# Two products at once on half the rows for the riding feed forward, and the first group's gates turned early

## The chip, the cores and the metric

The kernel runs on one core of a Trainium2 chip. The metric is the device time of one execution in microseconds. Three runs of the kernel before gave 1400.72 to 1401.02 us, median 1400.82. A further execution was profiled; all rows below are of that one.

## The reference, cut to what matters

Three blocks follow one another on 64 sequences of 200 tokens with 64 features each.

1. Token tower: an embedding row per token plus a position row, a layer norm, then two layers. A layer filters each feature along the sequence (a product in the frequency domain), adds the input, normalises, and runs a feed forward `gelu(x @ d1_w + d1_b) @ d2_w + d2_b` from 64 to 256 to 64 features, with residual and layer norm.
2. Attention with 8 heads: `sigmoid(q k^T * 8) v`, an output product, a relu, and a residual.
3. Mixture of experts: 8 experts, each `gelu(xn @ W1 + b1) @ W2 + b2` from 64 to 256 to 64. The two best experts of a token are added with softmax weights (the gates). All eight experts are computed for all tokens here, and the gates of the other six are zero.

## The kernel before, in words

Tokens lie on 100 partitions; a tile is half a sequence (100 tokens by 64 features), so there are 128 tiles. A group is 8 tiles, 16 groups in all. Within a group, tiles go in pairs: 400 columns (`NC`), with the even tiles' 64 features on partitions 0 to 63 and the odd tiles' on 64 to 127. Each engine (TensorE `pe`, ScalarE `act`, VectorE `dve`, GpSimd `pool`, SyncE `sp`) runs an own instruction list in an order written out by hand, and semaphores bind them.

**Stages.** After the embedding and the first layer comes the second layer's filter. Its feed forward is done on its own for the first two groups only (`AHEAD = 2`). The other 14 ride along in the attention stage: while group g's attention runs (two pairs p, b = 0 and 1, eight heads each), the function `feed_forward(g, k)` of every engine does step k of the feed forward of group g + 2, where k counts the heads: `along` calls it with k = b * 8 + h, and with 16 + k for the group before. The steps that matter here:

- k = 7: VectorE scales the normalised rows (`x_XN`). k = 8: TensorE transposes them into the bank `PF`, ScalarE writes the affine result `fXT` (128 partitions by 400).
- k = 9, 10, 11, 12 (lines 1162 to 1169 and 1063 to 1067): the up product. Step i takes parity i // 2 of the tiles and half i % 2 of the 256 outputs. The weights `D1Z` have 128 rows, of which those of the other parity are zero. `halves` (line 1117) splits a product into two of 64 output columns each. The result is in `PF`, and ScalarE's Gelu writes it to `fG`. Each step waits for the Gelu of the step before, since they share the bank.
- k = 14: the down product into `PF`. k = 15: VectorE adds the residual. k = 16: transposes back.

The attention around it: `query(pair, b, h)` computes the queries of two heads into the bank `PTT` and waits until both heads of the pair before have been read out (`a_tlow`). ScalarE casts them to the high half (`query_high`, line 1052), VectorE writes the low half (`query_low`, line 901). `scores` multiplies them with the rows of the pair, ScalarE's tanh reads the scores, `mix` multiplies with the values (line 1208). ScalarE's `relu(p - 1)` comes at h = 1 behind the step of the feed forward; TensorE's `transpose_out(p - 1)` at h = 2 waits for it. On TensorE the heads go two at a time; behind `query` stand the scores of the first head, the values or transposes of that place, an `along`, the scores of the second head, the mixing of the two heads before, and a second `along`.

**The expert stage** goes over 16 groups with 8 experts each. TensorE: `up` (four products of a group, split in halves, high and low), then `down` of the expert before. For the next group, `transpose_in` comes at e = 0, `logits` at e = 1, and `turn_gates` (a product with the identity that turns the 64 gate columns) at e = 5. ScalarE: `gelu` four times an expert, `high` of the next group at e = 0. VectorE: `weigh` (the down result times the gates), `low`, the normalisation of the group after the next, `route` in three parts (line 1359 on: top two, softmax, the gates `m_WG`), and `gates_out`, the copy `m_WT` of the turned gates. SyncE stores `m_WT` to DRAM and loads it again, spread over the partitions, as `m_WBS` (the function `gates`); `weigh` waits for it.

Group 0 has no group before it: its gates are turned at e = 1 behind the logits of group 1. They go to the free columns of the bank `PT[1]`, in which the rows of group 1 are transposed and its logits lie. VectorE's `begin` routes group 0 and normalises group 1 before the loop (`squares(1, 1)` and `scale(1, 1)` are the last); ScalarE's `begin` squares group 1; `down(2)` waits for `weigh(0)`, since the two down banks alternate.

Of the kernel before, what the change touches and what calls it, by code (L numbers as in the profile page):

```python
# [14 lines left out]
HID = 64  # L15
# [67 lines left out]
def build(nc, x, emb, pos, ln0_w, ln0_b, cw, fln_w, fln_b, d1_w, d1_b, d2_w, d2_b, iln_w, iln_b,  # L83
# [16 lines left out]
    with ctx:  # L100
# [706 lines left out]
        with ExitStack() as st:  # L807
# [46 lines left out]
            def fed(g):  # L854

                return not isinstance(g, int) or 0 <= g < GROUPS - AHEAD

            def along(step, g, k):

                if fed(g):  # L860
                    step(g, k)
                if fed(g - 1):
                    step(g - 1, 2 * HEADS + k)
# [171 lines left out]
            def _(act):  # L1035
# [18 lines left out]
                def feed_forward(g, k):  # L1054
                    if k in (3, 18):
                        i = k // 18
                        act.wait_ge(sem(f"x_cen{i}"), g + 1)
                        nc.scalar.activation(fSQ[:, i], fCEN[:, i], ACT.Square, scale=HID ** -0.5).then_inc(sem(f"x_sq{i}"), 1)
                    if k == 8:
                        act.wait_ge(sem("x_xt"), g + 1)  # L1060
                        nc.scalar.activation(fXT[:], PF[:, 0:NC], ACT.Identity, bias=FB[:, L1:L1 + 1],
                                             scale=FW[:, L1:L1 + 1]).then_inc(sem("x_xt_sb"), 1)
                    if 9 <= k <= 12:
                        i = k - 9
                        act.wait_ge(sem("x_h"), 4 * g + i + 1)
                        nc.scalar.activation(fG[:, i, :], PF[:, 0:NC], ACT.Gelu,
                                             bias=D1B[:, L1, i % 2:i % 2 + 1]).then_inc(sem("x_g"), 1)

# [20 lines left out]
                def main(g):  # L1089
                    for b in range(2):  # L1090
                        p = 2 * g + b
                        nxt, nb = p + 1, 1 - b
                        for h in range(HEADS):
                            n = p * HEADS + h
                            if h < HEADS - 2 or exists(nxt):
                                query_high(p * (HEADS // 2) + h // 2 + 1, (h + 2) % HEADS)
                            tanh(n, h % 4)
                            if exists(nxt):
# [14 lines left out]
            def _(pe):  # L1113
# [38 lines left out]
                def feed_forward(g, k):  # L1152

                    if k == 8:
# [6 lines left out]
                        last.then_inc(sem("x_xt"), 1)  # L1161
                    if 9 <= k <= 12:
                        i = k - 9
                        if i == 0:
                            pe.wait_ge(sem("x_xt_sb"), g + 1)
                        else:
                            pe.wait_ge(sem("x_g"), 4 * g + i)
                        halves(PF[:, 0:NC], D1Z[:, L1, i // 2, i % 2 * P:(i % 2 + 1) * P], fXT[:], P,
                               start=True, stop=True).then_inc(sem("x_h"), 1)
                    if k == 14:  # L1170
# [55 lines left out]
                def main(g):  # L1226
                    for b in range(2):
                        p = 2 * g + b
                        nxt, nb = p + 1, 1 - b
                        for h in range(0, HEADS, 2):  # L1230
                            n, k = p * HEADS + h, b * HEADS + h
                            pair = p * (HEADS // 2) + h // 2 + 1
                            if h < HEADS - 2:
                                query(pair, b, h + 2)
                            elif exists(nxt):
                                query(pair, nb, 0)
                            scores(n, b, h)
                            if h == 0 and not first(p):
# [43 lines left out]
        with ExitStack() as st:  # L1282
# [17 lines left out]
            PH = [pb(st, f"m_PH{i}", [P, 512]) for i in range(4)]  # L1300
            PY = [pb(st, f"m_PY{i}", [P, 512]) for i in range(2)]
            out_v = out.rearrange("b (u s) h -> s (b u) h", u=2)
            block = st.enter_context(nc.Block())
# [49 lines left out]
            def _(dve):  # L1353
# [53 lines left out]
                def gates_out(g):  # L1407
                    dve.wait_ge(sem("m_wt_ps"), g + 1)
                    if not first(g):
                        dve.wait_ge(sem("m_gates_stored"), g * 16)  # L1410
                    nc.vector.tensor_copy(WT[:], PWT).then_inc(sem("m_wt"), 1)

# [21 lines left out]
                def begin():  # L1434
                    route(0, 0, 0)
                    route(0, 0, 1)
                    centre(1, 1)
                    route(0, 0, 2)
                    squares(1, 1)
                    scale(1, 1)  # L1440

                def main(g, b):
                    nxt, nb = g + 1, 1 - b
                    for e in range(EXPERTS):
# [3 lines left out]
                        if exists(nxt):  # L1448
                            if e == 1:
                                low(nxt, nb)  # L1450
                            if e == 1 and first(g):
                                gates_out(0)
                        if exists(g + 2):
# [58 lines left out]
            def _(act):  # L1512
# [14 lines left out]
                def main(g, b):  # L1527
                    for e in range(EXPERTS):
                        gelu(g * EXPERTS + e, e)
                        if exists(g + 1) and e == 0:  # L1530
                            high(g + 1, 1 - b)
# [5 lines left out]
            def _(pe):  # L1537
# [11 lines left out]
                def turn_gates(g):  # L1549
                    pe.wait_ge(sem("m_wg"), g + 1)  # L1550
                    nc.tensor.matmul(PWT, WG[:], EYE[0:S, 0:S], start=True, stop=True).then_inc(sem("m_wt_ps"), 1)  # L1551

# [28 lines left out]
                def main(g, b):  # L1581
                    nxt, nb = g + 1, 1 - b
                    for e in range(EXPERTS):
                        n = g * EXPERTS + e
                        for i in range(4):
                            up(n, e, b, i)
                        if e > 0:
                            down(n - 1, e - 1)
# [6 lines left out]
                        if exists(nxt):  # L1595
                            if e == 0:
                                transpose_in(nxt, nb)
                            if e == 1:
                                logits(nxt, nb)
                            if e == 1 and first(g):  # L1600
                                turn_gates(0)
                            if e == 5:
# [48 lines left out]
```

## Time and profile before

| | us |
|---|---|
| Runs, median of 3 | 1400.82 |
| Profiled execution | 1399.84 |
| Its span | 1398.0 |
| Busy: TensorE, VectorE, ScalarE, GpSimd | 1180.3, 903.6, 880.6, 551.8 |
| Attention stage, per group of 8 tiles | 38.28 |
| Expert stage, per group in the steady part | 24.50 |

How to read it: the span runs from the first to the last instruction on the core. Busy times are per engine, and engines work beside one another, so they don't add up to the span. The 40 slices of the page show TensorE above 0.9 busy from the 13th slice (the attention stage begins near 365 us) to the end (1398 us), but for one slice near 980 us, where the expert stage begins; the granted clock falls in that slice too. The first quarter of the span is the embedding, the filters and the first layer, and is not touched.

### The profile page before, as it was taken

The numbers are of one execution on the slowest core, as the hardware profiler recorded it, in microseconds if no ns is written. First come the engines' busy times: TensorE is split into PE (matmuls) and PEld (weight loads), VectorE is DVE, ScalarE is ACT, GpSimd is POOL, SyncE is SP. The second block draws the span as 40 slices with busy tenths as digits, with TensorE's granted clock in tenths as the row PEclk, the third lists the DMA queues.
The fourth block names the chain that finished last, engine by engine and source line by source line (L and its number), as shares of the span: only waits on it lengthen the run. The fifth ranks groups of instructions, "written<-read, shape, count | busy, mean of one in ns | idle before, by whom it ended". The sixth has DMA issues, their size and how long they took to land. (4 is left out here: it accounts for less than half of the span.)

```text
span 1398.0 us, 37231 instructions
## 1 busy us (share of the span) xinstructions
PE 1180.3 (84%) x14447; PEld 933.7 (67%) x14447; DVE 903.6 (65%) x1659; ACT 880.6 (63%) x1516; POOL 551.8 (39%) x612
## 2 busy tenths in 40 slices
PE   0041779977499999999999999999599999999998
PEld 0041754455277777777777777788368888888886
DVE  1358658944566777777666666765476767677662
ACT  2010027711277777777777777777478888888886
POOL 6778017941102222222111222211265565656553
PEclk9955789988699999999999999999799999999999
DMA  4631220011000000000000000000223242322322
GB/s 57 125 66 20 64 87 1 0 60 52 1 2 2 3 0 0 0 0 0 0 0 0 0 0 0 0 2 2 49 67 91 61 102 59 88 67 68 92 61 61
DMA packets 72371, 49.26 MB, mean 35 GB/s; under 512 B 38381, under 2 KB 70419, under 8 KB 72275
## 3 DMA queue, kind: packets, MB, share of 16 engines
q1 hardware_dynamic: 69103, 45.04, 13.3%
q0 software_dynamic: 3200, 3.28, 1.4%
q8 instruction: 47, 0.77, 0.2%
q14 instruction: 21, 0.17, 0.0%
HBM read 44.46 MB, written 3.84 MB: 35 GB/s over the span
## 5 line engine op out<-in xcount | busy, mean ns | idle before, releaser
L1521 ACT ACTIVATE m_G<-m_PH,B1S,SC 128x400 f32<-128x400 f32 x512 | 308.8, 685 | 44.0 <-PE m_PH L787 43.6
L1073 ACT ACTIVATE a_AT<-a_PS,SC 100x800 f32<-100x800 f32 x256 | 237.3, 927 | 49.3 <-PE a_PS L1120 45.0
L1567 PE MATMUL m_PY<-m_G,W2S 128*64 128x400 f32 x1024 | 211.0, 501 | 3.7 <-DVE m_YW L1419 3.4
L901 DVE TENSOR_TENSOR a_TS<-a_PTT,a_TS 64x400 f16<-64x400 f32 x256 | 146.4, 572 | 87.0 <-ACT a_TS L1052 83.0
L1120 PE MATMUL a_PS<-a_TS,a_H 128*64 128x200 f16 (+1 forms) x2048 | 200.0, 250 | 0.0
L1120 PE MATMUL a_PS<-a_TS,a_L 128*64 128x200 f16 (+1 forms) x2048 | 199.9, 250 | 0.0
L1208 PE MATMUL a_PO<-a_AT,a_U 100*64 100x200 f32 x2048 | 196.3, 332 | 0.0
L787 PE MATMUL m_PH<-m_H,W1S 128*64 128x400 f16 x1024 | 191.6, 335 | 0.5 <-ACT m_G L1521 0.3
L787 PE MATMUL m_PH<-m_L,W1S 128*64 128x400 f16 x1024 | 191.3, 334 | 0.0
L1052 ACT CAST a_TS<-a_PTT 64x400 f16<-64x400 f32 x256 | 123.9, 484 | 65.1 <-PE a_PTT L1120 61.9
L1487 POOL TENSOR_TENSOR m_ACC<-m_ACC,m_YW 128x400 f32<-128x400 f32 x112 | 116.0, 1036 | 120.5 <-DVE m_YW L1419 120.5
L1000 POOL TENSOR_TENSOR a_RS<-a_SS,EPS_L 100x4 f32<-100x4 f32 x32 | 6.5, 202 | 383.1 <-DVE a_SS L877 383.1
L1208 PEld LDWEIGHTS a_PO<-a_AT,a_U 100*64 100x64 f32 x2048 | 146.5, 137 | 14.1
L1419 DVE SCALAR_TENSOR_TENSOR m_YW<-m_PY,B2S,m_WBS 128x400 f32<-128x400 f32 x128 | 80.7, 631 | 84.5 <-PE m_PY L1567 63.6
L1120 PEld LDWEIGHTS a_PS<-a_TS,a_L 128*64 128x64 f16 (+1 forms) x2048 | 123.2, 104 | 17.4 <-issue 8.9
L1120 PEld LDWEIGHTS a_PS<-a_TS,a_H 128*64 128x64 f16 (+1 forms) x2048 | 122.8, 104 | 16.0 <-issue 7.7
L1567 PEld LDWEIGHTS m_PY<-m_G,W2S 128*64 128x64 f32 x1024 | 106.9, 137 | 38.1 <-issue 4.4
L893 DVE COPY a_U<-a_PU 100x512 f32<-100x512 f32 x128 | 88.3, 690 | 64.9 <-PE a_PU L1120 63.7
L286 POOL DMA_INDIRECT Z<-in_L_tok_item_emb_dram,IDX x100 | 107.5, 1075 | 33.9 <-issue 30.2
L787 PEld LDWEIGHTS m_PH<-m_H,W1S 128*64 128x64 f16 x1024 | 97.8, 110 | 15.1 <-ACT m_G L1521 2.3
L787 PEld LDWEIGHTS m_PH<-m_L,W1S 128*64 128x64 f16 x1024 | 98.8, 111 | 10.5 <-issue 5.1
L628 ACT ACTIVATE f_SQ<-f_CEN 100x512 f32<-100x512 f32 x36 | 21.2, 623 | 87.8 <-DVE f_CEN L567 87.8
(222 smaller groups left out, 2214.4 us busy)
## 6 DMA issues: line engine op xcount, KB each, us to landing
m_WBS<-turn_dram SPq DMA_DIRECT2D x128, 200.0 KB, 3.9
T<-kernels_dram SPq DMA_DIRECT2D x32, 312.5 KB
out_dram<-m_OUT SPq DMA_DIRECT2D x16, 200.0 KB
Z<-in_L_tok_item_emb_dram,IDX POOLq DMA_INDIRECT x100, 3.3
W1N<-in_L_ffn_W_dram SPq DMA_DIRECT2D x2, 512.0 KB
POS<-in_L_tok_pos_emb_dram SPq DMA_DIRECT2D x2, 350.0 KB
W1R<-in_L_ffn_W_dram SPq DMA_DIRECT2D x1, 512.0 KB
W2S<-in_L_ffn_W_dram SPq DMA_DIRECT2D x1, 512.0 KB
```

Source lines behind the costliest of these rows:

```text
L286: nc.gpsimd.indirect_dma_start(Z[:, t, :], None, emb, bass.IndirectOffsetOnAxis(ap=IDX[:, t:t + 1], axis=0)).then_inc(sem(f"gathered{t // ...
L787: last = nc.tensor.matmul(out[lo:hi], w[:, lo:hi], x, **flags)
L893: nc.vector.tensor_copy(U[b][:, i, :, :].rearrange("s h d -> s (h d)"), PU[0:S, :]).then_inc(sem("a_u_sb"), 1)
L901: nc.vector.tensor_tensor(ts[other, h % 2, :], PTT[own, 0:NC], ts[own, h % 2, :], ALU.subtract).then_inc(sem("a_tlow"), 1)
L1052: nc.scalar.copy(TS[h // 2 % 2][own, h % 2, :], PTT[own, 0:NC]).then_inc(sem("a_tcast"), 1)
L1073: nc.scalar.activation(AT[k][:], PS[k % 2][0:S, :, 0:NC], ACT.Tanh, scale=SC[0:S, 0:1]).then_inc(sem("a_tanh"), 1)
L1120: last = nc.tensor.matmul(out[lo:hi], w[:, lo:hi], x, **flags)
L1208: last = nc.tensor.matmul(PO[bb * HID:(bb + 1) * HID, 0:SEQ], U[b][:, 2 * bb + jc, h, :], AT[h % 4][:, bb, jc * SEQ:(jc + 1) * SEQ], start ...
L1419: nc.vector.scalar_tensor_tensor(YW[e % 2][:], PY[e % 2][:, 0:NC], B2S[:, e:e + 1], WBS[:, e, :], ALU.add, ALU.mult).then_inc(sem("m_yw"), 1)
L1487: nc.gpsimd.tensor_tensor(ACC[b][:], ACC[b][:], YW[e % 2][:], ALU.add).then_inc(sem("m_acc"), 1)
L1521: nc.scalar.activation(G[e % 2][:, k, c, :], PH[i][:, 0:NC], ACT.Gelu, bias=B1S[:, e, c:c + 1], scale=SC[:, 2:3]).then_inc(sem("m_gelu"), 1)
L1567: last = nc.tensor.matmul(PY[e % 2][k * HID:(k + 1) * HID, 0:NC], W2S[:, e, c, :], G[e % 2][:, k, c, :], start=(c == 0), stop=(c == 1))
```

## The change

In the attention stage:

- The up product takes two steps (k = 9 and 11) in place of four. A step takes half c of the 256 outputs for both parities: two products of 64 rows by 128 columns, without `halves`, on the rows of the own parity only; parity 0 goes to the bank `PTT`, parity 1 to `PF`. ScalarE reads both with two Gelus. TensorE now also waits until the queries in `PTT` have been read out.
- `postponed`: at b = 1 and h = 2 and 4, `query` comes behind the scores of the first head and waits for the Gelu that reads `PTT`; on ScalarE the cast comes behind the tanh of that head.

In the expert stage, for group 0 alone: the gates are turned at e = 1 between expert 1's up and expert 0's down, into free columns of `PY[1]`; their copy `gates_out(0)` stands in VectorE's `begin`, ahead of `squares(1, 1)`; `transpose_in` and `high` of group 1 come at e = 1 in place of 0.

```diff
+            def postponed(g, b, h):
+                return fed(g) and b == 1 and h in (2, 4)
...
-                    if 9 <= k <= 12:
-                        i = k - 9
-                        act.wait_ge(sem("x_h"), 4 * g + i + 1)
-                        nc.scalar.activation(fG[:, i, :], PF[:, 0:NC], ACT.Gelu,
-                                             bias=D1B[:, L1, i % 2:i % 2 + 1]).then_inc(sem("x_g"), 1)
+                    if k in (9, 11):
+                        c = (k - 9) // 2
+                        act.wait_ge(sem("x_h"), 2 * g + c + 1)
+                        for par, bank in enumerate((PTT, PF)):
+                            nc.scalar.activation(fG[:, 2 * par + c, :], bank[:, 0:NC], ACT.Gelu,
+                                                 bias=D1B[:, L1, c:c + 1]).then_inc(sem("x_g"), 1)
...
+                            if postponed(g, b, h):
+                                tanh(n, h % 4)
                             if h < HEADS - 2 or exists(nxt):
                                 query_high(p * (HEADS // 2) + h // 2 + 1, (h + 2) % HEADS)
-                            tanh(n, h % 4)
+                            if not postponed(g, b, h):
+                                tanh(n, h % 4)
...
-                    if 9 <= k <= 12:
-                        i = k - 9
-                        if i == 0:
+                    if k in (9, 11):
+                        c = (k - 9) // 2
+                        if c == 0:
                             pe.wait_ge(sem("x_xt_sb"), g + 1)
                         else:
-                            pe.wait_ge(sem("x_g"), 4 * g + i)
-                        halves(PF[:, 0:NC], D1Z[:, L1, i // 2, i % 2 * P:(i % 2 + 1) * P], fXT[:], P,
-                               start=True, stop=True).then_inc(sem("x_h"), 1)
+                            pe.wait_ge(sem("x_g"), 4 * g + 2)
+                        pe.wait_ge(sem("a_tlow"), 2 * ((2 * g + 1) * (HEADS // 2) + c + 2))
+                        for par, bank in enumerate((PTT, PF)):
+                            own = slice(par * HID, (par + 1) * HID)
+                            last = nc.tensor.matmul(bank[:, 0:NC], D1Z[own, L1, par, c * P:(c + 1) * P], fXT[own],
+                                                    start=True, stop=True)
+                        last.then_inc(sem("x_h"), 1)
...
+                            if postponed(g, b, h):
+                                scores(n, b, h)
+                                pe.wait_ge(sem("x_g"), 4 * g + h - 1)
                             if h < HEADS - 2:
                                 query(pair, b, h + 2)
                             elif exists(nxt):
                                 query(pair, nb, 0)
-                            scores(n, b, h)
+                            if not postponed(g, b, h):
+                                scores(n, b, h)
...
+            PWT0 = PY[1][0:EXPERTS * GT, NC:NC + S]
...
-                    nc.vector.tensor_copy(WT[:], PWT).then_inc(sem("m_wt"), 1)
+                    nc.vector.tensor_copy(WT[:], PWT0 if first(g) else PWT).then_inc(sem("m_wt"), 1)
...
                     route(0, 0, 2)
+                    gates_out(0)
                     squares(1, 1)
                     scale(1, 1)
...
-                            if e == 1 and first(g):
-                                gates_out(0)
...
-                        if exists(g + 1) and e == 0:
+                        if exists(g + 1) and e == (1 if first(g) else 0):
                             high(g + 1, 1 - b)
...
                             up(n, e, b, i)
+                        if e == 1 and first(g):
+                            turn_gates(0)
                         if e > 0:
                             down(n - 1, e - 1)
...
-                            if e == 0:
+                            if e == (1 if first(g) else 0):
                                 transpose_in(nxt, nb)
                             if e == 1:
                                 logits(nxt, nb)
-                            if e == 1 and first(g):
-                                turn_gates(0)
```

## Rows read from the trace of the kernel before

**Rows 1.** Windows: length, busy of PE, PEld, DVE, ACT, POOL, then PEclk, DMA share, GB/s

```profile
625.00:663.28 38.28, 37.08 (x560) 29.69 (x560) 26.85 (x48) 28.92 (x51) 8.62 (x10) 1.00 0.00 0
```

**Rows 2.** Order of time in one attention group: start, duration, engine, line, operation [idle before]

```profile
625.01 0.91 PE L1120 MATMUL x_PF<-EYE,x_XN 100*64 100x100 f32 x16 [0.82 <-DVE x_XN L929]
...
627.20 0.58 DVE L901 TENSOR_TENSOR a_TS<-a_PTT,a_TS 64x400 f16<-64x400 f32 x1 [0.25 <-ACT a_TS L1052]
627.79 0.84 PE L1120 MATMUL x_PF<-x_XT,D1Z 128*64 128x400 f32 x4
...
628.68 0.59 ACT L1066 ACTIVATE x_G<-x_PF,D1B 128x400 f32<-128x400 f32 x1 [0.26 <-PE x_PF L1120]
...
629.17 0.51 ACT L1081 ACTIVATE a_RO<-a_PO,a_CB,SC 128x200 f32<-128x200 f32 x1
...
629.74 0.65 PE L1120 MATMUL a_PU<-EYE,a_RO 128*64 128x128 f32 x8
629.95 0.93 ACT L1073 ACTIVATE a_AT<-a_PS,SC 100x800 f32<-100x800 f32 x1
...
631.68 1.53 PE L1208 MATMUL a_PO<-a_AT,a_U 100*64 100x200 f32 x16
...
633.04 0.85 PE L1120 MATMUL x_PF<-x_XT,D1Z 128*64 128x400 f32 x4
...
633.71 0.35 PE L1120 MATMUL a_PTT<-a_H,AS 128*64 128x400 f16 x2
...
637.04 0.49 ACT L1052 CAST a_TS<-a_PTT 64x400 f16<-64x400 f32 x1
...
638.58 0.35 PE L1120 MATMUL a_PTT<-a_H,AS 128*64 128x400 f16 x2
```

**Rows 3.** Order of time on TensorE, in the first layer and in the expert stage

```profile
248.24 1.56 PE L694 MATMUL f_PY<-f_G,D 128*64 128x400 f32 x8 [0.38 <-ACT f_G L643]
249.73 0.65 PE L703 MATMUL f_PR<-EYE,f_R 128*100 128x128 f32 x4
...
1024.93 1.51 PE L1567 MATMUL m_PY<-m_G,W2S 128*64 128x400 f32 x8
...
1026.27 1.54 PE L787 MATMUL m_PT<-EYE,m_XN 100*64 100x100 f32 x32
```

**Rows 4.** Windows as in rows 1: start of the expert stage, one steady group

```profile
982.50:991.90 9.40, 0.00 (x0) 0.00 (x0) 5.88 (x18) 2.93 (x5) 5.04 (x6) 0.50 0.00 0
991.90:998.00 6.10, 6.03 (x50) 4.49 (x52) 1.07 (x3) 3.05 (x6) 2.11 (x4) 0.50 0.01 3
...
1007.40:1027.65 20.25, 17.68 (x164) 9.40 (x165) 14.77 (x32) 12.47 (x21) 11.98 (x13) 1.00 0.41 99
1027.65:1052.15 24.50, 24.50 (x279) 19.46 (x277) 17.28 (x36) 20.62 (x35) 14.69 (x18) 1.00 0.31 80
```

**Rows 5.** Order of time at the start of the expert stage, all engines

```profile
986.20 2.40 ACT L1521 ACTIVATE m_G<-m_PH,B1S,SC 128x400 f32<-128x400 f32 x4
...
987.28 0.27 DVE L1404 TENSOR_TENSOR m_WG<-m_OH 100x64 f32<-100x64 f32 x1
...
990.69 1.23 DVE L728 TENSOR_TENSOR m_XN<-m_CEN,m_RS 100x1024 f32<-100x1024 f32 x1 [2.58 <-POOL m_RS L754]
...
991.97 2.94 PE L787 MATMUL m_PT<-EYE,m_XN 100*64 100x100 f32 x32 [9.49 <-DVE m_XN L728]
...
1000.22 0.25 DVE L1411 COPY m_WT<-m_PT 64x100 f32<-64x100 f32 x1 [3.68 <-PE m_PT L1551]
...
1006.72 0.63 DVE L1419 SCALAR_TENSOR_TENSOR m_YW<-m_PY,B2S,m_WBS 128x400 f32<-128x400 f32 x1 [6.25 <-DMA m_WBS<-turn_dram]
...
1007.41 1.56 PE L1567 MATMUL m_PY<-m_G,W2S 128*64 128x400 f32 x8 [3.17 <-DVE m_YW L1419]
...
1016.74 0.30 PE L1551 MATMUL m_PT<-EYE,m_WG 100*64 100x100 f32 x1 [1.87 <-DVE m_WG L1404]
```

More of the change, by code:

```diff
@@ L1550, in turn_gates @@
                     pe.wait_ge(sem("m_wg"), g + 1)
-                    nc.tensor.matmul(PWT, WG[:], EYE[0:S, 0:S], start=True, stop=True).then_inc(sem("m_wt_ps"), 1)
+                    nc.tensor.matmul(PWT0 if first(g) else PWT, WG[:], EYE[0:S, 0:S], start=True, stop=True).then_inc(sem("m_wt_ps"), 1)
                 def up(n, e, b, i):
```

## The prediction

> **What bounds the kernel now.** I read the busy shares per stretch first, then the order of time inside one attention group, then the start of the expert stage. A steady attention group lasts 38.28 us, and TensorE is busy for 37.08 of them at the full granted clock (1.00, its 2.4 GHz level) [rows 1]: the stage goes at TensorE's pace, and its only pause of size is the 0.82 us before the riding feed forward's transposes [rows 2]. There are 14 such groups. In the expert stage a steady group is 24.50 us with TensorE busy for 24.50 [rows 4]. Between the two lies the start of the expert stage, where TensorE does nothing for 9.4 us (busy 0.00), then works at 0.50 of the clock, its 1.2 GHz level; it waits again for 3.17 us at 1007.41, and the rest of group 0, 1007.40 to 1027.65, holds only 17.68 busy us in 20.25 [rows 4, 5]. The change touches both places. Everything behind a saved microsecond is TensorE at its limit, so what TensorE truly gains reaches the end undiminished.
>
> **Part one: the riding up products, 14 groups.** Before: four up steps a group, each two products of 128 rows by 64 columns (half of the rows zeros), run side by side: the step at 633.04 is followed by the next operation at 633.71, so 0.67 us a step, 2.7 us a group. After: two steps, each two products of 64 rows by 128 columns. As many columns stream per product (400), so a step costs 0.67 us if its two products run side by side as the column halves do. On paper that gives back 1.34 us a group, 18.7 us in all. I don't expect that, for two reasons.
>
> The first is the change of shape. In the first layer's feed forward the engine goes from pairs of half width to products of full width: eight 128*64 products from 248.24 to 249.73 take 1.49 us [rows 3]. Eight such products with the same width behind them take 1.34 us (1024.93 to 1026.27, in the expert stage) [rows 3]. So a switch costs about 0.15 us. Each new step has two of them, four a group: 0.6 us. I bound one switch by 0 and 0.3 us (twice the row, as the new kind also cannot have its weights loaded ahead) and take 0.15, so a new step holds TensorE for 0.97, roughly 1.0 us.
> By the Trainium skill (TensorEngine Tiling, Key Properties) changing the tiling mode drains the engine, while changing the tile within a mode does not. The row agrees in kind, with 0.15 us. Leave the rule aside and the switches cost nothing, which is the lower bound above; the walk below then gains 0.54 us a group instead of 0.25.
>
> The second is ScalarE. Two activations now follow one step, one behind the other, with relu of the pair before behind both, and the query product has to wait for the first of them, as it shares the bank. I walk through one group from 625.01, with the starts of rows 2 and their durations (gelu 0.59, or 0.49 to the next one behind it; relu 0.51; tanh 0.93; cast 0.49; low part 0.58; scores 0.68; two heads of mixing 1.36; query 0.33) and 0.05 us for a hand-over:
> - Up step 1: TensorE is free at 627.79, but the step now waits for the low part that ends at 627.78, so 627.84. With the switches it streams from 627.99 to 628.66 and has ended at 628.83.
> - ScalarE: gelus 628.88 and 629.37, relu from 629.86 to 630.37. Before, relu started at 629.17.
> - TensorE: scores 628.83 to 629.51, query 629.53 to 629.87 (the wait for the first gelu is nearly hidden), then the output transposes wait for relu until 630.43. Before they started at 629.74. With the constant behind them they take 0.55, so the second scores start at 630.98; before, 0.68 ahead of the mixing at 631.68, so 631.00. So the whole first half gains nothing: the 0.67 us of the dropped step and the old wait for relu (0.26) are spent as 0.3 on switches and 0.63 on waits, 0.56 of that for relu.
> - Mixing ends at 633.03. Up step 2 streams 633.20 to 633.87, ended at 634.04. Its wait for the low part of the second query of that pair (about 632.8) is met. Scores 634.04 to 634.73; gelu from 634.09 to 634.69; query at 634.74; transposes of the next pair at 635.08, 0.69 long, with no fourth step behind them; scores at 635.77 instead of 636.10: gain 0.34.
> - ScalarE is late by then: second gelu to 635.18, tanh to 636.0, cast to 636.4, the two high parts of the next pair (0.7 together) to 637.1, next cast 637.6, low part 637.7 to 638.27. The next query waits for that: 638.33 instead of 638.58.
> So 0.25 us a group, 3.5 us in all. Its bounds: switches free, 0.54 (7.6 us); switches at 0.3 us, the same walk ends 0.2 us late (a loss of 2.7 us). Behind this place ScalarE and VectorE are as far as they were relative to TensorE, so the pause of 0.82 us [rows 2] moves along and neither shrinks nor grows. ScalarE's and VectorE's amount of work is unchanged. The eight new weight loads of full width a group (four a step) lie beside the products; that is in the bound of a switch.
>
> **Part two: the start of the expert stage, once.** Before, TensorE stood still until XN of group 1 ended (990.69 + 1.23) because the transposes of group 1 stood ahead of expert 1's products; only then came gates 0: turned at 999.81, copied at 1000.22, and 6.50 us later (two DMA stages) the first weighing at 1006.72 [rows 5]. After:
> - ScalarE's first gelus are unchanged: 986.20 to 988.60, 0.6 each. Expert 1's four products follow at 986.85 and then one per 0.67 us at the low clock level (TensorE has been idle since 982.4, and rows 4 show 0.50 after such a stretch), to 989.5. Gates turned by 990.05, copied by 990.35 on VectorE, whose m_WG was ready at 987.55.
> - That copy starts 10.1 us earlier than at 1000.22, so the first weighing could run from 996.6.
> - The price: VectorE waits at this copy with the sums of group 1's squares behind it. They come when the copy ends instead of when m_WG ends, 2.8 us later, and with them the square root on GpSimd and XN: 993.6 to 994.8. Transposes of group 1 start at 994.85, 2.9 us later than before. Meanwhile TensorE does expert 0's down products until 992.5, then idles 2.3 us.
> - The transposes end at 996.2 (2.4 GHz) or 997.6 (1.2 GHz, the pace of 991.97). High and low parts of group 1 take 1.6 us as before, uncovered now (before, expert 1's products covered them). Logits end at 998.5 or 1000.0.
> - Then expert 2's up, expert 1's down, expert 3's up, then expert 2's down, which waited for the first weighing until 1007.41. No wait for weighing is left: VectorE reaches it by 1000.1. Three steps of 1.35 us at 2.4 GHz: 1002.6, a gain of 4.8. With the low level until about 1002: 1005.1, gain 2.3. With the low level for two steps more: 1006.7, gain 0.7. After pauses of 2.3 and 1.8 us I take the middle one.
> - Behind it: of the 20.25 us from there to the end of group 1's first transposes, the work is 12 steps of 1.35 and the turned gates, 16.6 us. The rest, 3.6 us, are waits that come from routing group 1 too late (1.87 us at 1016.74 the largest [rows 5], the others for weighing and for ScalarE's pace behind it). Routing of group 1 now starts near 1000.1 instead of 1007.27, some 5 us earlier relative to TensorE, so these go, all but 0.1: 3.5.
> Sum for part two 5.8 us, bounds 4.2 and 8.3.
>
> **Sum.** The profiled execution took 1399.84 us (span 1398.0), the median of the runs is 1400.82, one more. Less 3.5 and 5.8: 1390.5 by the profiled one, 1391.5 by the median. That is the forecast. About 0.2% (2.8 us) is what a measurement here can tell from no change.
>
> **Rivals.**
> 1. Row halves don't run side by side. No row shows two products on different row groups; every pair seen is of column halves. Then a step streams 1.33 us: walked through as above, first scores 0.65 late, query at the end 1.1 us late, a group costs 1.1 us more, 15.4 in all. With part two: 1410. It decides from the point where a step holds TensorE for more than about 1.15 us. Against it: the column halves pair well, and the two row halves have operands and banks of their own.
> By the Trainium skill (TensorE: Matmul & The Clock Gate, Part 3) products in distinct row groups run concurrently; no run here shows it yet. By it this rival falls; without it I would give it more.
> 2. Attention gives nothing or a little less than nothing: switches of 0.3 us, or relu later than walked. Part two stays: 1395 to 1398. For it: the walk's gain is small, and it hangs on two hand-overs.
> 3. Both go well: switches nearly free (7.6 us) and the clock back early (8.3 us): 1385.
> 4. Part two gives nothing, as XN of group 1 is 2.9 us later and the two uncovered pauses keep the clock low: 1397.3, less than 0.3% off. Against it: the 3.17 and 1.87 us waits hang on the gates and routing alone, and both come early.
>
> **How the numbers follow.** Forecast 0.55 (own range 1387 to 1395), rival 1 0.1, rival 2 0.15, rival 3 0.15, rival 4 0.05. The range 1385.5 to 1398 holds all but rival 1 and a bit of rival 3. Faster: the forecast, rival 3, nearly all of 2, and 4 by half, 0.86; same 0.03; slower 0.11.
>
> **What would show it.** In the changed kernel's profile: (a) the riding up products: 112 instructions of 64*128 in place of 224 of 128*64, and the two of a step starting within a few hundredths of a us; starts 0.67 us apart show rival 1. (b) A gap near 0.15 us on either side of such a step. (c) The attention group: 38.03 us; 37.7 means cheap switches, 38.5 rival 2. (d) A new wait of TensorE for relu, about 0.56 us a group, ahead of the output transposes. (e) At the start of the expert stage, expert 1's products begin some 7 us ahead of XN of group 1 instead of behind it and its transposes, the WT copy stands ahead of that XN instead of 8 us behind it, no wait for weighing or for turned gates in group 0, and a new one of about 2.3 us before group 1's transposes. The forecast is wrong if (a) or (e) fails.

## The result, and the profile after

| | before | after |
|---|---|---|
| Runs, median, us | 1400.77 (4 runs, 1399.15 to 1401.02) | 1392.26 (4 runs, 1391.44 to 1393.08) |
| Span of the profiled execution, us | 1398.0 | 1391.1 |

The ratio of after to before is 0.9936, with a 95% interval of 0.9924 to 0.9948, so the change makes the kernel faster by 7 to 11 us. The forecast was 1391.5.

The page of the changed kernel, busy time by engine and the granted clock in 40 slices:

```profile
PE 1174.3 (84%) x14335; PEld 921.7 (66%) x14335; DVE 903.0 (65%) x1659; ACT 876.3 (63%) x1516; POOL 552.1 (40%) x612
...
PEclk9999989988699999999999999999899999999999
```

TensorE has 112 instructions fewer than before and 6 us less busy time; VectorE has the same work. To see where the time went I cut the span into three at instructions that both kernels have. The first start is VectorE's first row sum of the attention stage (`a_SUM`), the second the clearing of a tile that opens the expert stage (`m_ZERO`), the last the start of the last output (`m_OUT`). After:

```profile
L874 DVE TENSOR_REDUCE a_SUM<-X x32: 405/409/421, 364.9 to 945.0; 100x4 f32 x24, 100x4 f32<-100x256 f32 x8
...
L1371 DVE MEMSET m_ZERO<- x1: 392/392/392, 979.0 to 979.0; 128x400 f32 x1
...
L1446 DVE TENSOR_TENSOR m_OUT<-X,m_PT x16: 680/686/689, 1029.7 to 1387.3; 100x512 f32<-100x512 f32 x16
```

The three numbers behind the colon are durations in ns (lowest, median, highest), then come the first and the last start in us. Before, the same three points lie at 362.1, 980.2 and 1394.2. So up to the attention stage the changed kernel took 2.8 us more (its instructions there are the same), the attention stage went from 618.1 to 614.1 us, and the expert stage from 414.0 to 408.3.

**The attention group.** One group after, as windows (the columns are those of [rows 1]), then in order of time (start, duration, engine, line, operation, idle before). Read it against [rows 2]; the place lies 1.10 us later in this trace.

```profile
626.11:664.11 38.00, 36.53 (x552) 28.87 (x552) 26.82 (x48) 28.65 (x51) 8.62 (x10) 1.00 0.00 0
```

```profile
626.11 0.91 PE L1128 MATMUL x_PF<-EYE,x_XN 100*64 100x100 f32 x16 [0.82 <-DVE x_XN L933]
...
627.53 1.53 PE L1220 MATMUL a_PO<-a_AT,a_U 100*64 100x200 f32 x16
...
628.99 0.60 PE L1179 MATMUL a_PTT<-x_XT,D1Z 64*128 64x400 f32 x1
629.00 0.60 PE L1179 MATMUL x_PF<-x_XT,D1Z 64*128 64x400 f32 x1
...
629.43 0.49 PE L1179 MATMUL a_PTT<-x_XT,D1Z 64*128 64x400 f32 x1
...
629.86 0.27 PE L1128 MATMUL a_PS<-a_TS,a_H 128*64 128x200 f16 x2
...
629.98 0.59 ACT L1071 ACTIVATE x_G<-a_PTT,D1B 128x400 f32<-128x400 f32 x1 [0.46 <-PE x_PF L1179]
...
630.95 0.52 ACT L1086 ACTIVATE a_RO<-a_PO,a_CB,SC 128x200 f32<-128x200 f32 x1
...
631.52 0.65 PE L1128 MATMUL a_PU<-EYE,a_RO 128*64 128x128 f32 x8 [0.37 <-ACT a_RO L1086]
...
632.76 1.54 PE L1220 MATMUL a_PO<-a_AT,a_U 100*64 100x200 f32 x16
...
634.23 0.60 PE L1179 MATMUL a_PTT<-x_XT,D1Z 64*128 64x400 f32 x1
...
635.11 0.27 PE L1128 MATMUL a_PS<-a_TS,a_H 128*64 128x200 f16 x2
...
639.40 0.36 PE L1128 MATMUL a_PTT<-a_H,AS 128*64 128x400 f16 x2
```

The two products of a step start 0.01 us apart: they run side by side. Each of them stands in the trace as two instructions, the passes of an fp32 product, here at 628.99 and 629.43. Step 1 holds TensorE for 0.97 us, not for the 0.67 that its products stream: the mixing from 627.53 streams for 1.36 us, to 628.89, and the next scores start at 629.86. Of the 0.30 us on top, 0.10 lie ahead of the step and 0.10 behind each pass (0.44 and 0.43 us from start to start, 0.33 by the stream). The output transposes then wait for relu (0.37 us of idle engine, 0.54 us counted from the end of the stream, as an ending product's last 0.17 us count as busy). The next query starts 639.40, which is 13.29 us behind the transposes, against 13.57 before: 0.28 us a group.

**The start of the expert stage.** First windows, then in order of time; it lies 1.11 us earlier than in [rows 5].

```profile
985.80:991.50 5.70, 5.65 (x26) 2.79 (x26) 1.43 (x5) 3.98 (x7) 1.29 (x4) 0.53 0.03 7
991.50:994.00 2.50, 0.23 (x6) 0.24 (x8) 1.23 (x1) 0.00 (x0) 2.42 (x2) 1.00 0.49 136
994.00:998.00 4.00, 2.33 (x46) 2.02 (x43) 1.40 (x3) 0.89 (x2) 1.81 (x4) 0.56 0.98 233
998.00:1001.00 3.00, 3.00 (x43) 2.84 (x40) 1.89 (x8) 1.46 (x3) 1.02 (x1) 0.50 0.56 122
...
1003.92:1020.70 16.78, 16.73 (x165) 11.45 (x163) 11.70 (x23) 14.19 (x25) 10.66 (x12) 1.00 0.29 72
```

```profile
985.81 0.54 PE L787 MATMUL m_PH<-m_H,W1S 128*64 128x400 f16 x2 [4.85 <-ACT m_G L1537]
...
989.05 0.25 DVE L1428 COPY m_WT<-m_PY 64x100 f32<-64x100 f32 x1 [2.60 <-PE m_PY L1567]
...
992.49 1.23 DVE L728 TENSOR_TENSOR m_XN<-m_CEN,m_RS 100x1024 f32<-100x1024 f32 x1 [2.59 <-POOL m_RS L754]
...
993.76 2.27 PE L787 MATMUL m_PT<-EYE,m_XN 100*64 100x100 f32 x32 [2.31 <-DVE m_XN L728]
...
997.71 0.21 PE L787 MATMUL m_PT<-WRS,m_H 128*64 128x8 f16 x2 [1.67 <-DVE m_L L735]
...
1003.92 1.57 PE L1583 MATMUL m_PY<-m_G,W2S 128*64 128x400 f32 x8
```

The 9.49 us pause has become two of 4.85 and 2.31, and a third of 1.67 ahead of the logits is new. Expert 2's down product, which waited for the first weighing, starts 24.9 us behind the clearing of the tile (979.0) against 27.2 (1007.41 less 980.2), without a wait: 2.3 us gained. From there to the end of the next transposes (1020.70, before 1027.65) nothing is idle any more: 16.73 busy us in 16.78, against 17.68 in 20.25 [rows 4]. That is another 3.5 us.

### The profile page after: what moved, and what is told of

It is laid out like the page before. It is cut to its first block and busy times, and to the rows that moved or that the text cites. A ratio compares the mean times of both kernels' runs of the same rounds, so it can differ in the third digit from the quotient of the medians.

```text
span 1391.1 us, 36991 instructions
## 1 busy us (share of the span) xinstructions
PE 1174.3 (84%) x14335; PEld 921.7 (66%) x14335; DVE 903.0 (65%) x1659; ACT 876.3 (63%) x1516; POOL 552.1 (40%) x612
## 5 line engine op out<-in xcount | busy, mean ns | idle before, releaser
L1128 PE MATMUL a_PS<-a_TS,a_H 128*36 128x200 f16 (+1 forms) x2048 | 200.2, 251 | 0.0
L1128 PE MATMUL a_PS<-a_TS,a_L 128*36 128x200 f16 (+1 forms) x2048 | 199.6, 250 | 0.0
L1128 PEld LDWEIGHTS a_PS<-a_TS,a_H 128*36 128x36 f16 (+1 forms) x2048 | 119.8, 104 | 25.7 <-issue 18.6
L1128 PEld LDWEIGHTS a_PS<-a_TS,a_L 128*36 128x36 f16 (+1 forms) x2048 | 121.3, 105 | 10.6 <-issue 3.2
```

What stands on the lines that cost most here:

```text
L1128: last = nc.tensor.matmul(out[lo:hi], w[:, lo:hi], x, **flags)
```

## The experiments

The table gives each kernel's median, the ratio to the kernel before beside which it ran with its 95% interval, the length of an attention group (first to last start of `x_XT`, by 13), and the expert stage from `m_ZERO` to the start of the last `m_OUT`.

| kernel | median | ratio | group | expert stage |
|---|---|---|---|---|
| before | 1400.77 | | 38.28 | 414.0 |
| after | 1392.26 | 0.9936 (0.9924 to 0.9948) | 38.00 | 408.3 |
| att_only | 1396.54 | 0.9975 (0.9964 to 0.9986) | 38.01 | 412.5 |
| moe_only | 1397.70 | 0.9978 (0.9968 to 0.9987) | 38.28 | 408.7 |
| same_rows | 1410.63 | 1.0075 (1.0058 to 1.0092) | 39.33 | 409.5 |
| two_cols | 1408.53 | 1.0058 (1.0041 to 1.0075) | 39.05 | 408.6 |
| relu_first | 1383.59 | 0.9882 (0.9866 to 0.9899) | 37.42 | 408.8 |
| squares_first | 1388.49 | 0.9924 (0.9907 to 0.9940) | 38.01 | 405.0 |
| rows_later_only | 1394.42 | 0.9961 (0.9949 to 0.9974) | 38.01 | 410.8 |
| logits_later | 1386.78 | 0.9905 (0.9888 to 0.9922) | 38.00 | 404.1 |
| all_three | 1378.65 | 0.9847 (0.9830 to 0.9865) | 37.43 | 404.1 |
| rows_sooner | 1379.84 | 0.9856 (0.9836 to 0.9876) | 37.37 | 404.2 |
| centre_later | 1378.22 | 0.9848 (0.9834 to 0.9861) | 37.28 | 403.8 |

One thing is needed to read it. The start of the attention stage wanders between 361.8 and 365.6 us over these traces, though the code ahead of it is the same in all; medians of single kernels carry this, the two stage columns don't. So I judge the steps by the stages, each of which comes from one trace of its kernel.

**The attention part alone (att_only).** The hunks of the attention stage, and none of the expert stage's.

> The change's attention part alone; the expert stage as before. Theory (the two parts are independent, each as large as read from the two traces: 0.28 us a group over 14 groups, 3.9 us in all): 1396.9 us, attention group 38.00 us, and the expert stage's start with its old waits (9.5, 3.2 and 1.9 us of TensorE). Rival (the attention gain is a shift that the old start of the expert stage would swallow): 1400 to 1401.

1396.54 us, group 38.01. The old waits are there, with one smaller than before (0.8 in place of 1.9 us):

```profile
PE m_PT L787 <- DVE m_XN L728: 9.9, 1, 9.9
PE m_PY L1583 <- DVE m_YW L1435: 3.2, 1, 3.2
...
PE m_PT L1567 <- DVE m_WG L1420: 0.8, 1, 0.8
```

Each line is who waited for whom, the sum in us, how often, the longest. The attention gain stands by itself. But the old expert stage took 412.5 us here and 414.0 in the kernel before, with the same code: 1.5 us that neither part made. The granted clock differs between the two: here it is 1.00 from 16.0 us behind the clearing of the tile (976.8) on, in the kernel before it is still 0.50 at 17.8 us behind it (998.0 in [rows 4]).

```profile
992.80:994.80 2.00, 2.00 (x39) 1.10 (x36) 0.33 (x1) 1.95 (x4) 0.00 (x0) 1.00 0.00 0
```

**The expert part alone (moe_only).** The hunks of the expert stage, attention as before.

> The change's expert part alone; attention as before. Theory: attention group 38.28 us, and 6.0 us less between the end of attention and the end: 1394.8 us. Rival (the place of the clock's fall and return is luck of the phase in which the attention stage ends, which this kernel leaves where it was before): between 2.5 and 7 us less, 1393.8 to 1398.3, with another duration of group 1's first transposes than 2.27 us.

1397.70 us, so the theory's 1394.8 was missed by 2.9. The stage is 408.7 in place of 414.0, 5.3 us less; but by the medians it is 3.6 us less than the 1401.26 of the kernel before in this batch (1.8 to 4.5 by the interval), and against att_only's old start it is 3.8 less. Part of the difference can be the wandering start, which no run separates. So what the expert part is worth is not settled: 3.6 to 5.7 us. The rival had a mechanism right: group 1's first transposes, 32 products, took 1.59 us here, 2.27 in the changed kernel and 2.93 in att_only. It is the same work at the full clock, in part at the low level, and wholly at the low level.

```profile
996.40 1.59 PE L787 MATMUL m_PT<-EYE,m_XN 100*64 100x100 f32 x32 [3.40 <-DVE m_XN L728]
```

**The two products on the same rows (same_rows).**

```diff
-                            own = slice(par * HID, (par + 1) * HID)
+                            own = slice(0, HID)
```

Both products read the same rows here, and the odd tiles' result is left out.

> The changed kernel, but both up products of a riding step read the same 64 rows (0 to 63) of weights and tokens, so the odd tiles' result is left out of the computation; counts, widths and banks are the same. Theory (the two products run at once because they lie on different row groups): here they run one after the other, a step streams 1.33 instead of 0.67 us, the attention group grows by 1.38 us to about 39.4 and the kernel by 19 us, to 1411. Rival (products in different banks overlap whatever their rows, or the starts in the trace are only modelled side by side): group 38.0 us, 1392.3.

1410.63 us, group 39.33: the theory's 39.4 and 1411. And the products are one behind the other, 0.77 us apart:

```profile
514.88 1.53 PE L1220 MATMUL a_PO<-a_AT,a_U 100*64 100x200 f32 x16
516.34 0.94 PE L1179 MATMUL a_PTT<-x_XT,D1Z 64*128 64x400 f32 x2
517.11 0.83 PE L1179 MATMUL x_PF<-x_XT,D1Z 64*128 64x400 f32 x2
517.87 0.27 PE L1128 MATMUL a_PS<-a_TS,a_H 128*64 128x200 f16 x2
```

So it is the distinct row halves that let the pair overlap, not the two banks. Had they not, the change would have made the kernel slower, as the first rival of the prediction said.

**Column halves in the new order (two_cols).**

```diff
-                            last = nc.tensor.matmul(bank[:, 0:NC], D1Z[own, L1, par, c * P:(c + 1) * P], fXT[own],
-                                                    start=True, stop=True)
+                            last = halves(bank[:, 0:NC], D1Z[:, L1, par, c * P:(c + 1) * P], fXT[:], P,
+                                          start=True, stop=True)
```

> The changed kernel, but each riding product is again split into two halves of 64 columns on all 128 rows (half of them zeros), so that no change of shape is left, in the new order with two steps and two banks. Theory: each step streams 1.33 us instead of 0.67 with two switches of 0.15: 0.5 us later behind step 1 (through relu), 1.0 us behind step 2; group about 38.98 us, kernel 1406. Rival (ScalarE's chain of two gelus and relu sets the group's length, so what TensorE does with the products hardly counts): group 38.0 to 38.3, 1392 to 1397.

1408.53 us, group 39.05 for 38.98. Here no shape changes:

```profile
515.75 1.53 PE L1219 MATMUL a_PO<-a_AT,a_U 100*64 100x200 f32 x16
517.14 0.89 PE L1128 MATMUL a_PTT<-x_XT,D1Z 128*64 128x400 f32 x4
517.86 0.84 PE L1128 MATMUL x_PF<-x_XT,D1Z 128*64 128x400 f32 x4
518.53 0.26 PE L1128 MATMUL a_PS<-a_TS,a_H 128*64 128x200 f16 x2
```

From the start of mixing to the scores it is 2.78 us, against 2.99 in same_rows, with the same stream of products (1.36 and 1.33 us). So there and back, the change of shape costs 0.21 us there, about 0.1 each way, and 0.09 us are lost with no change of shape at all. Over the bare stream same_rows loses 0.30. In the changed kernel the stretch around step 2, from mixing at 632.76 to the scores at 635.11, is 2.35 us with 1.36 of mixing and 0.67 of the step: 0.32, or 0.16 each way if it is put down to two switches. It also shows what the new order alone does, with products as costly as before: 0.77 us a group lost. The order needs the cheap pair.

**Relu ahead of the Gelus (relu_first).**

```diff
-                            along(feed_forward, g, b * HEADS + h)
                             if h == 1 and exists(p - 1):
                                 relu(p - 1, nb)
+                            along(feed_forward, g, b * HEADS + h)
```

> The changed kernel with ScalarE's relu of the pair before put ahead of the two Gelus of step 1 (in every group). Theory (what step 1 saves is lost on TensorE's wait for relu, which stands behind two Gelus): ScalarE is idle for 0.46 us there, so the Gelus come no later, the output transposes start about 0.5 us earlier, all that follows in the walk too: attention group 37.5 us in place of 38.00, kernel 1392.3 - 7 = 1385. Rival (the Gelus, the tanh behind them and the low part that step 2 waits for set the pace, relu is only the last name on the list): the wait for relu goes and another takes its place, group 37.9 to 38.1, 1392.

1383.59 us, group 37.42: 0.58 us less a group, the theory a little better than written. Relu fills the pause, and the transposes come 0.53 us earlier behind the step:

```profile
626.22 0.60 PE L1179 MATMUL a_PTT<-x_XT,D1Z 64*128 64x400 f32 x1
...
626.65 0.51 ACT L1086 ACTIVATE a_RO<-a_PO,a_CB,SC 128x200 f32<-128x200 f32 x1
...
627.21 0.59 ACT L1071 ACTIVATE x_G<-a_PTT,D1B 128x400 f32<-128x400 f32 x1
...
628.22 0.60 PE L1128 MATMUL a_PU<-EYE,a_RO 128*64 128x128 f32 x8
```

2.00 us from step 1 to the transposes, 2.53 in the changed kernel (628.99 to 631.52), and the first Gelu is 0.99 us behind the step in both. So the saved product time was indeed lost on relu's place. This edit gives more than the change's attention part did.

**The squares ahead of the gates' copy (squares_first).**

```diff
-                    gates_out(0)
                     squares(1, 1)
+                    gates_out(0)
```

> The changed kernel with VectorE's sums of group 1's squares put ahead of the copy of group 0's gates. Theory (that copy holds the chain to group 1's rows back by 2.3 us of TensorE's idle time): XN of group 1 starts 2.7 us earlier, the transposes begin right behind expert 0's down products, expert stage from its first instruction to the last output 406 to 407 us in place of 408.2 to 409.5, kernel 1390. Rival (the next work is late anyway and the low clock eats it): the stage stays above 408.

The stage is 405.0 us, 3.3 less than in the changed kernel, where the theory had 1.3 to 2.3 (406 to 407); the median is 1388.49. XN starts at 987.54, 10.5 us behind the clearing of the tile in place of 13.5, and the transposes follow with no idle time of TensorE ahead of them:

```profile
987.54 1.23 DVE L728 TENSOR_TENSOR m_XN<-m_CEN,m_RS 100x1024 f32<-100x1024 f32 x1 [0.28 <-POOL m_RS L754]
...
989.15 1.68 PE L787 MATMUL m_PT<-EYE,m_XN 100*64 100x100 f32 x32
```

They also took 1.68 us in place of 2.27, at more of the full clock: that is 0.6 us of the excess, and the rest was not traced. It shows that the price named in the prediction (XN of group 1 2.9 us later) was real, and avoidable.

**Only the rows one expert later (rows_later_only).** The gates of group 0 are turned behind the logits again, in the old bank:

```diff
-                        if e == 1 and first(g):
-                            turn_gates(0)
...
+                            if e == 1 and first(g):
+                                turn_gates(0)
```

> The changed kernel, but group 0's gates are turned and copied at the old place (behind the logits of group 1, in the old bank); only the transposes and the high parts of group 1 come one expert later. Theory (both halves of the edit count: the row move frees expert 1's products and keeps TensorE at work, the early gates free the weighing and with it the routing): the copy of the gates comes 17 us behind the stage's first instruction in place of 10, the wait for the first weighing is back with 1 to 3 us, the wait for turned gates at expert 5 too; stage 409 to 411 us, kernel 1394. Rival (the early gates are worth nothing, only the row move counts): 407.5 to 408.5, kernel 1392 or below, as the rows of group 1 are ready 2.9 us earlier here.

The stage is 410.8 us, median 1394.42; the copy comes 16.7 us behind the clearing of the tile. The waits for the first weighing and for the turned gates are back:

```profile
PE m_PY L1584 <- DVE m_YW L1436: 2.4, 2, 2.2
PE m_PT L1568 <- DVE m_WG L1421: 1.9, 1, 1.9
```

So the row move gives 1.7 to 3.2 us (410.8 against the old start's 412.5 and 414.0), and the early gates give 2.5 more even though they hold XN back. Both halves count, the early gates clearly; 1.7 us is hardly more than the 1.5 by which the old stage differs between two traces.

**The logits behind expert 2's up products (logits_later).** With the squares first, and

```diff
+                        if e == 2 and first(g):
+                            logits(nxt, nb)
                         if e > 0:
                             down(n - 1, e - 1)
```

> As the kernel with the squares first, and group 1's logits are computed behind expert 2's up products in place of ahead of them, so that these products cover the high and low parts. Theory (the pause of 1.67 us ahead of the logits is on the path): another 1.3 to 1.7 us less than that kernel, stage 404.5 to 405.5, kernel 1388.5. Rival (the routing of group 1 then ends too late for its gates at expert 5): the pause moves there, stage as in that kernel.

404.1 us, 0.9 less than squares_first. The pause ahead of the logits went from 1.69 to 0.3 us, but 1.3 us turned up where the rival put it, at the turned gates:

```profile
PE m_PT L1567 <- DVE m_WG L1421: 1.3, 1, 1.3
...
PE m_PT L787 <- DVE m_L L735: 0.3, 1, 0.3
```

Mixed: theory and rival are both at work, and the stage differs by up to 1.5 us between traces with the same code, so this gain is not settled. For it speaks that all four traces with this edit (here and in the three kernels below) show 403.8 to 404.2, against 405.0 in the one without it.

**The three together (all_three).**

> The changed kernel with the three edits that helped: relu ahead of the Gelus, the squares' sums ahead of the copy of the gates, group 1's logits behind expert 2's up products. Theory (they lie in two stages that follow one another, so they add): attention group 37.42 us, expert stage 404 to 405 us from its first instruction, kernel 1392.3 - 8.2 - 4 = 1380. Rival (the phase in which the clock falls and returns at the start of the expert stage takes back part): stage 405.5 to 406.5, 1382.

1378.65 us, ratio 0.9847 (0.9830 to 0.9865), group 37.43, stage 404.1. They add up, as the theory said (1380). It is 22 us less than the kernel before.

**The rows sooner (rows_sooner)**, to see whether the pause of 0.82 us, which the prediction left in place, is on the path:

```diff
-                    if k in (7, 22):
+                    if k in (6, 22):
```

On GpSimd, the riding group's factor also comes ahead of that of the group before.

> As all_three, and in the attention stage VectorE scales the riding group's rows one head sooner (k = 6 in place of 7), for which GpSimd computes their factor ahead of that of the group before. Theory (the 0.82 us that TensorE waits for these rows in every group is on the path, and comes from their place: they stand behind a copy and are slowed from 0.69 to 1.46 us by GpSimd's large operation beside them): the wait goes, the next copy comes 0.1 us later; group 36.7 us, kernel 1370. Rival (VectorE's list is full there, so the wait only changes its name): group 37.3 to 37.5, 1379 to 1381.

The theory fell. The 0.82 us went and the operation is back at 0.68 us, but the group is 37.37 in place of 37.43, and the median is not lower. A new wait stands ahead of step 1:

```profile
621.58 0.42 DVE L874 TENSOR_REDUCE a_SUM<-X 100x4 f32 x1 [1.64 <-POOL X L1020]
...
624.33 0.60 PE L1179 MATMUL a_PTT<-x_XT,D1Z 64*128 64x400 f32 x1 [0.68 <-DVE a_TS L905]
```

VectorE stood idle 1.64 us until GpSimd had written rows into X (`x_b`), and the low part that step 1 needs is queued behind.

**The centring later (centre_later).** On top of that kernel, VectorE's `centre(nxt)` at h = 0 stands behind `query_low`.

> As rows_sooner, and VectorE centres the next pair's rows behind the copy and the low part of that head in place of ahead of them. Theory (the wait that took the place of the 0.82 us is VectorE's own: it stood idle 1.64 us ahead of that centring until GpSimd had written the rows, and the low part that step 1 waits for stood behind): the low part comes about 0.5 us earlier, TensorE's wait of 0.68 us ahead of step 1 falls to 0.2, group 36.9 us, kernel 1372.5. Rival (the centring then delays the chain of the next pair, or ScalarE's cast sets that low part): group 37.2 to 37.4, 1377 to 1380.

1378.22 us, group 37.28, a step of 0.09 us where 0.47 was expected. The wait ahead of step 1 fell to 0.18 us as the theory said, and the wait ahead of the query at h = 4 of the other pair grew from 0.29 to 0.61:

```profile
584.43 0.60 PE L1179 MATMUL a_PTT<-x_XT,D1Z 64*128 64x400 f32 x1 [0.18 <-DVE a_TS L905]
608.51 0.36 PE L1128 MATMUL a_PTT<-a_H,AS 128*64 128x400 f16 x2 [0.61 <-DVE a_TS L905]
```

What else ate the expected gain was not traced further. By its median this kernel can't be told from all_three.

## Why the prediction came out right, and where it was weak

- **The forecast**: 1391.5 for a measured 1392.26; gain 9.3 forecast, 8.5 by the medians, 9.7 by the two stages of the profiled pair (4.0 and 5.7), less the 2.8 us by which this trace's start was late.
- **The pair runs side by side**: right, 0.01 us apart; same_rows shows why and what the first rival would have cost (1.05 us a group against before, walked to 1.1). The Trainium skill's rule (TensorE: Matmul & The Clock Gate, Part 3) that products in distinct row groups run concurrently is borne out by these two traces.
- **The switches**: sized from the first layer's row at 0.15 us each, 0.30 a step. A step took 0.30 and 0.32 us over its stream in the changed kernel and 0.30 in same_rows, so the size was right and the bound of 0.3 for one switch too wide. The place was not: sign (b) had 0.15 on either side, and a third of it lies between the two passes. The clause that the new kind cannot have its weights loaded ahead is borne out: the first weight load of step 1 (PEld) starts with its product at 628.99, where in the kernel before, at the step of 633.04, it started 0.17 us ahead. By the Trainium skill (TensorEngine Tiling, Key Properties) a change of tiling mode drains the engine; the traces agree in kind, with these prices.

```profile
628.99 0.18 PEld L1179 LDWEIGHTS a_PTT<-x_XT,D1Z 64*128 64x128 f32 x1 [0.29 <-DVE a_TS L905]
```

```profile
632.87 0.32 PEld L1120 LDWEIGHTS x_PF<-x_XT,D1Z 128*64 128x64 f32 x4
```

- **The walk**: shifted by 1.10 us, it foretold the first Gelu at 629.98 (629.98), relu 630.96 (630.95), transposes 631.53 (631.52), the second mixing's end within 0.02, the next query 639.43 (639.40). It gave 0.25 us a group, and 0.28 came. Waits were misread only in name: 0.56 us for relu shows as 0.37 idle, since the tail of the product ahead counts as busy.
- **The pause of 0.82 us moves along**: right, 0.82 after as before, and rows_sooner shows that even its removal gives 0.06 us.
- **The early gates**: copy foretold at 989.0 (shifted), came at 989.05; XN 992.5, came 992.49; pauses of 2.3 and 1.8, came 2.31 and 1.67; expert 2's down product 1004.0, came 1003.92.
- **The waits behind it**: right, 0.05 us left of 2.57, and the stretch is 3.5 us shorter, as forecast. The size of part two, 5.8 us, came as 5.7 in this pair; the other readings put it lower, at 4.2 against att_only's start and at 3.6 by moe_only's median.
- **What was weaker than it looked**: the level of the clock at the start of the expert stage. I chose the middle of three cases. In the windows after, the granted clock was 0.53 before 991.5 (near 1.2 GHz), 1.00 (2.4 GHz) from there to 994, 0.56 and then 0.50 until 1001, and 1.00 from 1003.92 on; so the transposes, from 993.76, ran in part at each level, where the prediction had them wholly at one. Two traces with the same old code differ by 1.5 us there, three with the new code (after, moe_only, relu_first) by 0.5, and same_rows by 1.2. Yet the length of the transposes alone says little: the stage was 408.7 and 408.8 where they took 1.59 us (moe_only, relu_first), and 408.3 where they took 2.27. That the sum met 5.7 so nearly is in part luck.
- **Not foreseen**: that relu's place was worth more than the whole attention part. The walk held all that was needed to see it: relu's inputs were ready, and ScalarE idle, ahead of the first Gelu.

## What to carry to other kernels

Where one engine saves time by doing two products at once, walk the other engine's list behind them, as here two Gelus in a row pushed relu 0.7 us back (630.95, less the 1.10 us, against 629.17) and ate what the first step gave; then look for an operation that can go into the pause ahead of them. In a prologue, ask of every operation put ahead of others which chain stands behind it in the same list: the gates' copy freed one chain and held up another by 2.9 us, and one line's order gave both. And a pause with a name on it is on the path only until the next wait: 0.82 us removed gave 0.06.

## What the runs showed of the hardware

- Two fp32 products of 64 rows by 128 columns on different row halves and into different banks start 0.01 us apart; on the same rows, into different banks, 0.77 us apart.
- A step of full-width fp32 products on half the rows, between half-width products on all rows, takes 0.30 to 0.32 us more than its stream, in thirds ahead of it and behind each of its two passes in the changed kernel. Against column halves in the same order it is 0.21 us.
- Unexpected: the clock behind TensorE's long pause fell and rose in other places from kernel to kernel. The same 32 transposes took 1.59, 2.27 and 2.93 us in three kernels with the clock full, mixed and low, and the old start of the expert stage took 412.5 and 414.0 us with the same code.
- The first 360 us of the kernel wander by 3.8 us between thirteen profiled executions with the same code there. An edit worth 4 us needs the medians and the stage's length in more than one trace: the old expert stage differed by 1.5 us between two.
